# GpSimd's head sums over panel 8 wait for VectorE's low part of the first attended tile

## The chip, the cores and the metric

The kernel is one launch on all 8 cores of a Trainium2 chip. Each core computes 4 of the 32 images and writes its own part of the output. The metric is the device time in microseconds of the slowest core. The timed executions and the profiled one are of the same program.

## The reference, cut to what matters

```python
def reference(x, cls_tok, log_dt, Lambda, wq, wk, wv, wo, bases, alphas):
    h = tok_ref(log_dt, Lambda, x, 1024)            # (32, 128, 1024): sums of exp(dt*Lambda*pos)
    h = concatenate([cls_tok, h], axis=1)           # 129 rows for an image
    h = h + attn_ref(layernorm(h), wq, wk, wv, wo)  # 32 heads of 32, 8 key/value heads
    h = h + ffn_ref(layernorm(h), bases, alphas)    # W = sum_k alpha_k * bases_k, h @ W.T
    return h
```

Attention is causal, and within its first 128 positions every earlier position is kept. The first row (the class token) can attend only to itself, so its attention output is its own value vector, repeated for the heads of a group. That product with `wo` can be made with a `wo` whose rows are added up over the four heads of each group: these are the "head sums" of this case.

## The kernel before

A prelude makes the token rows and the feed-forward weights; it takes the first third of the time. Then comes the transformer part, which this case is about. Its work is written out by hand as one list of steps, `schedule()`, and every engine walks that same list and issues what it has to do for each step. So the order on an engine is fixed, and between engines only semaphores order anything.

The weights come in 14 panels of 256 columns: panel 0 for values, 1 for keys, 2 to 5 for queries, 6 to 9 for `wo`, 10 to 13 for the feed-forward part. SP loads panel n into `stage[n % 2]` (line 1009). ScalarE copies it into a high part (L1111), and VectorE (L1237, panels 2 to 8) or GpSimd (L1053, from panel 9 on) subtracts that to get the low part. A product is then three matmuls: high by high, high by low, low by high (L1318).

For the panels of `wo` GpSimd has one more step, `("sums", n)`: three additions of 128x512 over the four heads of each group, from `stage` into `wsum` (L1069). TensorE multiplies `wsum` with the class token's value in step `("oc", n - 6)` (L1386), and VectorE adds the product to `xc` (L1308). The next panel in the same stage buffer is loaded only when both the low part and the sums have read it.

Attention runs in 8 units (`UNIT`), each of one image and 16 heads. For unit u the steps are: `sc` (scores on TensorE L1412; VectorE adds the mask, L1260, and takes the row's extreme, L1264), `ex` (ScalarE, L1139), `t` (transposes L1423, copied by ScalarE L1151), `on` (VectorE adds the class token's exponential to the sums, L1270, and takes the reciprocal, L1272), `rb` (GpSimd spreads it to `recb`, L1080), `a` and `ac` (transposed by TensorE L1431, copied into `ob` by ScalarE L1121), `pv` (values, L1440), `am` (VectorE multiplies into `ob`, L1276), `al` (ScalarE makes the high part of the attended tile in `th`, L1128) and `tl` (VectorE makes its low part in `tl`, L1248, and increments `attended`). `ac` of the next unit overwrites `ob`, so it waits for `attended`. Steps `("o", ...)` multiply with the `wo` panels; VectorE adds them to `x` (L1303).

In the stretch of this case, VectorE also finishes the last query block: it makes the product with the cosine (L1204), a shuffle (L1205), the product with the sine (L1215), and adds both (L1217). This last addition releases the scores of unit 3. Its step is `("q", 7)`; `("tl", 0)` comes after it in the list. Both operands of L1215, L1217, L1237, L1248, L1270 lie in SBUF, as do those of the head sums. L1260, L1276, L1303 and L1308 read one operand from PSUM; L1264 reads only one.

GpSimd's order here is `("rb", 1)`, `("sums", 8)`, `("rb", 2)`, `("low", 9)`, `("sums", 9)`, `("rb", 3)`.

Of the kernel before, what the change touches and what calls it, by code (L numbers as in the profile page):

```python
# [44 lines left out]
V_PANEL, K_PANEL, Q_PANEL, O_PANEL, F_PANEL = 0, 1, 2, 6, 10  # L45
# [805 lines left out]
def place_of(panel):  # L851

    if panel < RING or panel == F_PANEL:
        return min(panel, RING)
    place = panel % RING if panel < F_PANEL else (panel - 1) % RING
    return {0: 1, 1: 0}.get(place, place)
# [11 lines left out]
def transformer(nc, mem, io, block):  # L868
# [16 lines left out]
    with ExitStack() as ctx:  # L885
# [79 lines left out]
        attended = sem("attended")  # L965
# [35 lines left out]
        @block.sync  # L1001
        def _(sp):
            load_rows(sp, mem, io, range(STEPS - 1, STEPS), xn[1], mem["rows_loaded"][1])
            for n in range(2, PANELS):

                sp.wait_ge(split_low, n - 1)
                need(sp, sum_ready, min(n - 2, F_PANEL - 1) - O_PANEL + 1)
                src = io["panels"][n] if n < F_PANEL else io["wf"][n - F_PANEL].rearrange("p i n -> p (i n)")
                sp.dma_start(stage[n % 2][:], src).then_inc(panel_loaded[n % 2], 16)
                if n == K_PANEL + 3:  # L1010
                    for b in range(NB):
                        sp.dma_start(x[:, b, :], io["x_tok"][:, b, :]).then_inc(x_loaded, 16)
            stores = 0
            for step in SEQ:
                if step[0] == "f":
                    sp.wait_ge(item_taken, ITEM[step] + 1)
                    _, p, b = step
                    sp.dma_start(io["out"][b, :, panel_cols(p)], x[:, b, panel_cols(p)]).then_inc(stored, 16)
                    stores += 1
                elif step[0] == "fc":  # L1020
                    sp.wait_ge(item_taken, ITEM[step] + 1)
                    sp.dma_start(io["out_cls"], xc[0:CW, 0:P]).then_inc(stored, 16)
                    stores += 1
            sp.wait_ge(stored, 16 * stores)

        def norm_rows(kind, tile):
            return slice(0, CW) if (kind, tile) == ("m", CLS) else slice(0, P)

        @block.gpsimd
        def _(pool):  # L1030
            pool.wait_ge(const_loaded, 48)
            for k in range(XK):
                pool.wait_ge(mem["tok_stored"][k], 16 * len(range(k, STEPS, XK)))
            pool.wait_ge(mem["rows_turned"], 6)
            for t in pr:
                nc.gpsimd.memset(t[:].rearrange("p (n k) -> p n k", k=TZ)[:, :, T:TZ], 0.0).then_inc(zeros_ready, 1)
            for step in SEQ:
                kind = step[0]
                if kind in STATS:
                    i = NORMS[STATS[kind], step[1]]  # L1040
                    rows = norm_rows(STATS[kind], step[1])
                    pool.wait_ge(var_ready, i + 1)
                    nc.gpsimd.tensor_tensor(rstd[i % 2][rows, :], mv[i % 2][rows, 1:2], minus_half[rows, :],
                                            ALU.pow).then_inc(rstd_ready, 1)
                if kind == "low" and step[1] not in VECTOR_SPLITS:
                    n = step[1]
                    pool.wait_ge(split_high, n + 1)

                    if n - 1 in VECTOR_SPLITS:
                        pool.wait_ge(split_low, n)  # L1050
                    for k in range(4):
                        c = slice(IC * PW // 4 * k, IC * PW // 4 * (k + 1))
                        last = nc.gpsimd.tensor_tensor(wl[place_of(n)].rearrange("p i n -> p (i n)")[:, c], stage[n % 2][:, c],  # L1053
                                                       wh[place_of(n)].rearrange("p i n -> p (i n)")[:, c].bitcast(F32),
                                                       ALU.subtract)
                    last.then_inc(split_low, 1)
                elif kind == "sums":
                    n = step[1]
                    pool.wait_ge(panel_loaded[n % 2], 16 * (n // 2 + 1))
                    if n - O_PANEL >= 2:  # L1060

                        pool.wait_ge(item_ready, ITEM["oc", n - O_PANEL - 2] + 1)
                    out = wsum[n % 2][:]
                    of_head = stage[n % 2][:].rearrange("p (k m n) -> p k m n", k=2, m=GROUPS)
                    for m in range(1, GROUPS):
                        done = sum_ready if m == GROUPS - 1 else sum_chain
                        if m > 1:
                            pool.wait_ge(sum_chain, (GROUPS - 2) * (n - O_PANEL) + m - 1)
                        nc.gpsimd.tensor_tensor(out, of_head[:, :, 0] if m == 1 else out, of_head[:, :, m],  # L1069
                                                ALU.add).then_inc(done, 1)  # L1070
                elif kind == "rb":
                    u = step[1]
                    pool.wait_ge(on_done, u + 1)

                    if u >= 1:
                        pool.wait_ge(spread_turned, u)
                    else:
                        pool.wait_ge(item_taken, ITEM["v", NB - 1] + 1)
                        pool.wait_ge(item_ready, ITEM["ckt",] + 1)
                    nc.gpsimd.tensor_copy(recb.rearrange("p (m j d) -> p m j d", m=4, j=4),  # L1080
                                          rec[u % 2][:].rearrange("p (j m) -> p m j", m=4).unsqueeze(3)
                                          .broadcast_to([P, 4, 4, HD])).then_inc(spread, 1)
                elif kind in ("k", "q") and step != LAST_ROPE:
                    r = ROPES[step]
                    if kind == "q":
                        pool.wait_ge(item_taken, ITEM[step] + 1)
                    else:
                        pool.wait_ge(key_ready, step[1] + 1)
                    both = lambda ap: ap.rearrange("p (b t) -> p b t", t=T)
                    sin = rope[:, 1:2, :].broadcast_to([P, NB, T])  # L1090
                    nc.gpsimd.tensor_tensor(both(rs[r % 2][:]), both(rs[r % 2][:]), sin, ALU.mult).then_inc(sin_done, 1)  # L1091
                    pool.wait_ge(sin_done, r + 1)
                    out = rotated(step)
                    nc.gpsimd.tensor_tensor(out, out, rs[r % 2][:],
                                            ALU.add if kind == "q" else ALU.subtract).then_inc(roped, 1)

        @block.scalar
        def _(act):
            for step in SEQ:
# [22 lines left out]
                elif kind == "al":  # L1122
                    kb = UNIT[step[1]][1]
                    act.wait_ge(divided, step[1] + 1)
                    if step[1] == 0:

                        act.wait_ge(item_ready, ITEM["q", 2 * GROUPS - 1] + 1)
                    nc.scalar.activation(parts_of(step)[0], source_of(step), ACT.Identity,  # L1128
                                         bias=vcol[:, kb:kb + 1]).then_inc(high_ready, 1)
                elif kind == "ex":  # L1130
                    _, u, j = step
                    par = u % 2
                    act.wait_ge(top_ready, 4 * u + j + 1)
                    if j == 0:

                        need(act, on_done, u - 1)
                    for m in range(4):
                        v = quarter_of(pr[par], j)[:, m, :]
                        last = nc.scalar.activation(v, v, ACT.Exp, scale=-1.0, bias=top[par][:, 4 * j + m:4 * j + m + 1],  # L1139
                                                    accum_out=sums[par][:, 4 * j + m:4 * j + m + 1])  # L1140
                    last.then_inc(exped, 1)
                    if j == 3:

                        need(act, on_done, u - 1)
                        nc.scalar.activation(ecls[par][:], top[par][:], ACT.Exp).then_inc(ecls_ready, 1)
                elif kind == "t":
                    _, u, j = step
                    act.wait_ge(pt_ready, 4 * u + j + 1)

                    need(act, pv_done, u)  # L1150
                    nc.scalar.activation(pt[j][:], pT[:], ACT.Copy).then_inc(pt_copied, 1)  # L1151
# [365 lines left out]
```

## Time and profile before

| | us |
|---|---|
| timed executions: median | 316.75 |
| timed executions: lowest | 316.34 |
| timed executions: highest | 340.6 |
| profiled execution, its own time | 314.95 |
| its span, from the first to the last instruction of the slowest core | 313.1 |
| spans of the cores | 307.9 to 313.1 |

Busy on the slowest core: TensorE 263.4 us (84% of the span), weight loads 237.5 (76%), VectorE 208.8 (67%), ScalarE 164.0 (52%), GpSimd 154.1 (49%). An engine's busy share is an average over stages; what one wait is worth is read where it happens. In the rows further down a time such as 176.49 is the start of an instruction in microseconds from the start of the span, and the number after it is how long it took.

### The profile page before, as it was taken

What the parts mean: (1) busy time and instruction counts of PE and PEld (TensorE: products, weight loads), DVE (VectorE), ACT (ScalarE), POOL (GpSimd) and SP (SyncE); (2) the same over time, 40 slices, a digit from 0 to 9 for tenths busy, and PEclk for the clock granted to TensorE, in tenths of its full rate; (3) what the DMA queues carried; (4) which work ended last, traced back from release to release, by engine and by line L of the source; (5) the groups of instructions that cost most, each with busy time, mean ns of one, the idle gap of its engine ahead of it and who ended that gap; (6) DMA issues with size and microseconds to landing.
All of it is one profiled execution on the core that took longest, in us unless ns stands there. A gap on an engine that the chain in (4) does not pass through costs nothing.

```text
span 313.1 us, 7669 instructions; the slowest of 8 cores (307.9 to 313.1 us)
## 1 busy us (share of the span) xinstructions
PE 263.4 (84%) x3084; PEld 237.5 (76%) x3084; DVE 208.8 (67%) x373; ACT 164.0 (52%) x446; POOL 154.1 (49%) x127
## 2 busy tenths in 40 slices
PE   0086539676599999999999789999998999999996
PEld 0086438575499988998786477877987899999996
DVE  1999978799844843565949998996897785321111
ACT  2899815287606040046787697877988634300000
POOL 3568999999820365850586619200010088650000
PEclk9998556799779999999999999999999999999999
DMA  4958988765572363301233003400000003411111
GB/s 117 361 159 304 333 287 268 226 225 145 130 227 116 147 258 134 136 0 30 107 134 136 0 1 137 136 2 0 3 1 2 0 13 130 180 39 50 43 43 52
DMA packets 17203, 37.66 MB, mean 120 GB/s; under 512 B 9840, under 2 KB 12432, under 8 KB 13840
## 3 DMA queue, kind: packets, MB, share of 16 engines
q1 hardware_dynamic: 15872, 28.76, 28.4%
q0 software_dynamic: 1152, 8.39, 7.7%
q8 instruction: 25, 0.41, 0.5%
q14 instruction: 10, 0.08, 0.1%
q10 hardware_dynamic: 144, 0.02, 0.1%
HBM read 24.57 MB, written 8.40 MB: 105 GB/s over the span
## 4 chain that ended last, share of the span: by engine, by line
PE 65%; DVE 11%; POOL 7%; ACT 5%; issue 5%; DMA 5%; SPq 0%; DVEq 0%; ACTq 0%; POOLq 0%
PE pI L1318 35%; PE pS L1318 17%; PE pT L1423 4%; PE pO L1440 2%; PE pS L1412 2%; DMA small<-in_small 2%; ACT pr L1139 2%; POOL work L416 2%; POOL C L385 2%; DMA x_tok<-xk 1%; DMA wfs<-x_tok 1%; POOL work L417 1%; PE pW L718 1%; PE pI L1352 1%; DVE tl L1248 1%
## 5 line engine op out<-in xcount | busy, mean ns | idle before, releaser
L1139 ACT ACTIVATE pr<-pr,top 128x128 f32<-128x128 f32 x128 | 49.7, 395 | 24.1 <-DVE top L1264 24.1
L1318 PE MATMUL pI<-w,th 128*128 128x256 f32 x208 | 39.2, 288 | 1.3 <-DVE x L1303 1.2
L698 PE MATMUL pW<-pick,base 128*128 128x32 bf16 x768 | 21.3, 184 | 21.5 <-POOL pick L367 16.8
L698 PEld LDWEIGHTS pW<-pick,base 128*128 128x128 bf16 x768 | 20.6, 102 | 22.1 <-POOL pick L367 16.9
L718 PE MATMUL pW<-work 128*64 128x64 f32 x512 | 21.2, 244 | 16.3 <-DVE work L680 8.5
L1303 DVE TENSOR_TENSOR x<-pI,x 128x256 f32<-128x256 f32 x37 | 15.4, 420 | 28.8 <-PE pI L1318 28.8
L1318 PEld LDWEIGHTS pI<-w,th 128*128 128x128 f32 x208 | 32.3, 191 | 2.7 <-DVE x L1303 1.5
L718 PEld LDWEIGHTS pW<-work 128*64 128x64 f32 x512 | 19.2, 156 | 18.0 <-issue 15.7
L1091 POOL TENSOR_TENSOR rs<-rs,rope 128x512 f32<-128x512 f32 x9 | 15.5, 1724 | 32.4 <-DVE rs L1205 19.2
L1318 PE MATMUL pI<-w,tl 128*128 128x256 f32 x104 | 29.4, 282 | 0.0
L1318 PE MATMUL pI<-wh,th 128*128 128x256 f32 x96 | 28.3, 295 | 0.0
L1151 ACT ACTIVATE pt<-pT 128x512 f32<-128x512 f32 x32 | 18.9, 590 | 15.9 <-PE pT L1423 12.7
L1318 PE MATMUL pI<-wh,tl 128*128 128x256 f32 x96 | 27.1, 283 | 0.0
L1318 PE MATMUL pI<-wl,th 128*128 128x256 f32 x96 | 27.1, 283 | 0.0
L1139 ACT ACTIVATION_READ_ACCUMULATOR pr<-pr,top 128x1 f32 x128 | 24.7, 193 | 0.0
L1080 POOL COPY last_tokens<-rec 128x512 f32<-128x512 f32 x8 | 6.8, 855 | 35.4 <-DVE rec L1272 35.4
L1264 DVE TENSOR_REDUCE top<-pr 128x4 f32<-128x516 f32 x32 | 22.1, 691 | 1.1
L1260 DVE TENSOR_TENSOR pr<-pS,mask 128x512 f32<-128x512 f32 x32 | 21.6, 674 | 1.6 <-PE pS L1412 1.6
L1423 PE MATMUL pT<-ident,pr 128*128 128x128 f32 x128 | 19.8, 277 | 3.2 <-ACT pt L1151 3.0
L1318 PEld LDWEIGHTS pI<-wh,th 128*128 128x128 f32 x96 | 18.3, 191 | 3.4 <-issue 3.4
L1318 PE MATMUL pI<-th,w 128*128 128x512 f32 x64 | 20.8, 396 | 0.0
L1318 PEld LDWEIGHTS pI<-w,tl 128*128 128x128 f32 x104 | 19.8, 191 | 0.0
(245 smaller groups left out, 778.1 us busy)
## 6 DMA issues: line engine op xcount, KB each, us to landing
stage<-in_panels SPq DMA_DIRECT2D x10, 1024.0 KB, 5.4
base<-in_bases POOLq DMA_DIRECT2D x8, 1024.0 KB, 9.3
wf<-wfs SPq DMA_DIRECT2D x4, 1024.0 KB, 7.0
stage<-wf SPq DMA_DIRECT2D x4, 1024.0 KB, 5.0
x<-x_tok SPq DMA_DIRECT2D x4, 512.0 KB, 8.8
out_tokens<-x SPq DMA_DIRECT2D x16, 128.0 KB, 1.9
x_tok<-xk SPq DMA_DIRECT2D x10, 128.0 KB, 3.8
wfs<-x_tok SPq DMA_DIRECT2D x2, 512.0 KB, 3.9
```

Of the source, the lines that this page charges most:

```text
L385: G_.tensor_tensor(t[:], t[:], mpart("C"), ALU.mult).then_inc(scaled, 1)
L698: last = nc.tensor.matmul(pW[n % 2 if n < LATE else 1][:, i, OB * b:OB * (b + 1)], base[n % NBASE][:, b, P * i:P * (i + 1)], pick[:, NPART ...
L718: last = nc.tensor.matmul(pK[i % 2][64 * r:64 * r + NB * NA, q * NBT:(q + 1) * NBT], G[u][:, h * NB * NA:(h + 1) * NB * NA], b[u][:, h * N ...
L1080: nc.gpsimd.tensor_copy(recb.rearrange("p (m j d) -> p m j d", m=4, j=4), rec[u % 2][:].rearrange("p (j m) -> p m j", m=4).unsqueeze(3) .b ...
L1091: nc.gpsimd.tensor_tensor(both(rs[r % 2][:]), both(rs[r % 2][:]), sin, ALU.mult).then_inc(sin_done, 1)
L1139: last = nc.scalar.activation(v, v, ACT.Exp, scale=-1.0, bias=top[par][:, 4 * j + m:4 * j + m + 1], accum_out=sums[par][:, 4 * j + m:4 * j ...
L1151: nc.scalar.activation(pt[j][:], pT[:], ACT.Copy).then_inc(pt_copied, 1)
L1260: V_.tensor_tensor(v, four(pS[j]), mask[:].unsqueeze(1).broadcast_to([P, 4, T]), ALU.add).then_inc(masked, 1)
L1264: V_.tensor_reduce(tops(top[par], j), with_zero(pr[par], j), AX.X, ALU.min).then_inc(top_ready, 1)
L1303: V_.tensor_tensor(res, bank[:, 0:PW], res, ALU.add).then_inc(item_taken, 1)
L1318: last = nc.tensor.matmul(out, lhs(a, i), rhs(b, i), start=(i == blocks.start and k == 0), stop=(i == blocks.stop - 1 and k == 2))
L1423: last = nc.tensor.transpose(pT[:, m * T:(m + 1) * T], pr[u % 2][:, c:c + T], ident[:])
```

## The change

Before the head sums of panel 8 (`O_PANEL + 2`), GpSimd waits until `attended` is 1, which is when VectorE has made the low part of the first attended tile. Nothing else is changed: no instruction is added to or taken from an engine's work, and the sums of panels 6, 7 and 9 have no such wait.

```diff
                 elif kind == "sums":
                     n = step[1]
                     pool.wait_ge(panel_loaded[n % 2], 16 * (n // 2 + 1))
+                    if n == O_PANEL + 2:
+
+                        pool.wait_ge(attended, 1)
                     if n - O_PANEL >= 2:
 
                         pool.wait_ge(item_ready, ITEM["oc", n - O_PANEL - 2] + 1)
```

GpSimd's program around the sums of panel 8, before. The first COPY is `("rb", 1)`, the `wsum` rows are the sums of panel 8, the second COPY is `("rb", 2)`, the next four instructions are `("low", 9)`:

```order
L1080 COPY last_tokens<-rec 128x512 [waits spread_turned,on_done]
L1069 TENSOR_TENSOR wsum<-stage 128x512 [waits item_ready,panel_loaded0]
L1069 TENSOR_TENSOR wsum<-wsum,stage 128x512 [waits sum_chain] x2
L1080 COPY last_tokens<-rec 128x512 [waits spread_turned,on_done]
L1053 TENSOR_TENSOR w<-stage,w 128x512 [waits split_low,split_high]
```

The same place in the changed program, where the lines below the edit have numbers that are higher by 3:

```order
L1083 COPY last_tokens<-rec 128x512 [waits spread_turned,on_done]
L1072 TENSOR_TENSOR wsum<-stage 128x512 [waits item_ready,attended,panel_loaded0]
L1072 TENSOR_TENSOR wsum<-wsum,stage 128x512 [waits sum_chain] x2
L1083 COPY last_tokens<-rec 128x512 [waits spread_turned,on_done]
L1053 TENSOR_TENSOR w<-stage,w 128x512 [waits split_low,split_high]
```

No row has moved; the first sum has one more semaphore to wait for.

## Rows read from the trace of the kernel before

**Rows 1.** Median span and granted TensorE clock of the cores of each die.
```profile
die 0 (median of its cores): 311.5 us, clock 0.951
die 1 (median of its cores): 310.7 us, clock 0.959
```
**Rows 2.** The chain that ended last, in order of time: start, us, what.
```profile
174.92 1.19 DVE QT L1217
...
176.49 1.77 DVE tl L1248
...
179.08 1.07 PE pO L1440 x8
...
189.68 1.93 ACT pr L1139 x11
```
**Rows 3.** VectorE's timeline: start, us, instruction, count, idle time before and releaser.
```profile
174.19 0.69 DVE L1215 TENSOR_TENSOR rs<-rs,rope 128x512 f32<-128x512 f32 x1
174.92 1.65 DVE L1217 TENSOR_TENSOR QT<-QT,rs 128x512 f32<-128x512 f32 x1
176.49 1.75 DVE L1248 SCALAR_TENSOR_TENSOR tl<-ob,vcol,th 128x512 fp32r<-128x512 f32 x1
...
182.75 0.16 DVE L1270 TENSOR_TENSOR ecls<-sums,ecls 128x16 f32<-128x16 f32 x1
```
**Rows 4.** GpSimd's timeline, the same columns.
```profile
173.03 1.27 POOL L1069 TENSOR_TENSOR wsum<-stage 128x512 f32<-128x512 f32 x1
174.38 3.32 POOL L1069 TENSOR_TENSOR wsum<-wsum,stage 128x512 f32<-128x512 f32 x2
183.27 0.61 POOL L1080 COPY last_tokens<-rec 128x512 f32<-128x512 f32 x1 [5.57 <-DVE rec L1272]
187.15 5.48 POOL L1053 TENSOR_TENSOR w<-stage,w 128x512 fp32r<-128x512 f32 x4 [3.27 <-DVE w L1237]
192.59 1.26 POOL L1069 TENSOR_TENSOR wsum<-stage 128x512 f32<-128x512 f32 x1
193.94 2.67 POOL L1069 TENSOR_TENSOR wsum<-wsum,stage 128x512 f32<-128x512 f32 x2
```
**Rows 5.** Line 1248 on core 5, then core 0: ns, least/median/most.
```profile
L1248 DVE SCALAR_TENSOR_TENSOR tl<-ob,vcol,th x8: 743/744/1755, 176.5 to 254.5; 128x512 fp32r<-128x512 f32 x8
L1248 DVE SCALAR_TENSOR_TENSOR tl<-ob,vcol,th x8: 742/744/1752, 174.5 to 252.5; 128x512 fp32r<-128x512 f32 x8
```
**Rows 6.** VectorE's timeline beside GpSimd's work on panel 9.
```profile
184.72 2.28 DVE L1237 TENSOR_TENSOR w<-stage,w 128x2048 fp32r<-128x2048 f32 x1
...
188.25 0.74 DVE L1248 SCALAR_TENSOR_TENSOR tl<-ob,vcol,th 128x512 fp32r<-128x512 f32 x1
...
189.88 0.69 DVE L1260 TENSOR_TENSOR pr<-pS,mask 128x512 f32<-128x512 f32 x1 [0.23 <-PE pS L1412]
190.61 0.69 DVE L1264 TENSOR_REDUCE top<-pr 128x4 f32<-128x516 f32 x1
...
194.05 1.20 DVE L1270 TENSOR_TENSOR ecls<-sums,ecls 128x16 f32<-128x16 f32 x1
```
**Rows 7.** ScalarE's timeline around the first attended tile.
```profile
175.29 0.71 ACT L1128 ACTIVATE th<-ob,vcol 128x512 fp32r<-128x512 f32 x1
...
178.34 0.60 ACT L1121 ACTIVATE ob<-pO 128x512 f32<-128x512 f32 x1 [1.85 <-DVE tl L1248]
```
**Rows 8.** TensorE's timeline in the same stretch, and the class token's next product.
```profile
174.99 1.05 PE L1386 MATMUL pI<-wsum,ctop 128*32 128x256 f32 x4
176.62 1.17 PE L1412 MATMUL pS<-KT,QT 32*128 32x128 f32 x32 [0.58 <-DVE QT L1217]
177.72 0.66 PE L1423 MATMUL pT<-ident,pr 128*128 128x128 f32 x4
...
184.05 1.05 PE L1386 MATMUL pI<-wsum,ctop 128*32 128x256 f32 x4
```
**Rows 9.** Windows: length; busy us of PE, PEld, DVE, ACT, POOL; clock, DMA, GB/s.
```profile
260.00:290.00 30.00, 30.00 (x265) 29.99 (x264) 9.27 (x18) 4.93 (x4) 15.72 (x13) 1.00 0.24 85
```

## The prediction

> **What bounds the kernel now.** I read the spans first: the two dies differ by 0.8 us, and both show the same granted clock within 0.01 [rows 1]. So no disturbed die hides what is read on the slowest core, core 5. Next comes the chain that ended last. Over most of the transformer part it is TensorE; in one stretch behind the change's place it is busy for 30.00 of 30 us [rows 9]. But at 175 us, just where panel 8's head sums run, the chain leaves TensorE: VectorE's last query addition L1217, then the low part L1248, then ScalarE's copy into `ob`, then TensorE's value product L1440 at 179.08 [rows 2, 7]. That is the only stretch which the changed wait can touch directly, so the whole question is what these links become.
>
> The reader is to see two durations there that don't fit. L1248 took 1.75 us at 176.49, while its median over eight is 0.744 and its least 0.743 [rows 3, 5]. L1217 took 1.65 us, while L1215, of the same shape and with two operands in SBUF as well, took 0.69 just ahead of it [rows 3]. GpSimd was in its second and third head sum of panel 8 at that time: they start at 174.38 and take 3.32 us together, where the same two for panel 9 took 2.67 [rows 4]. So all of them are stretched together: the two VectorE instructions by 0.96 and 1.01 us, GpSimd's two by 0.65. Core 0 has the same single long L1248 of 1.75 us [rows 5], so it isn't a chance of one core.
>
> **What the change does, step by step.** It removes no work and adds none. It holds the three sums from 173.03 until L1248 is done. A wait that is already met costs nothing visible beside them; the first sum waits for three semaphores in place of two.
>
> *L1217.* With GpSimd idle I give it L1215's 0.69. It ends at 174.92 + 0.69 = 175.61 and no longer at 176.57.
>
> *L1248.* It also needs the high part from ScalarE, which ends at 175.29 + 0.71 = 176.00 [rows 7]; until now that was hidden behind L1217. Allowing 0.03 for the start, L1248 runs from 176.03 to 176.03 + 0.74 = 176.77. Before, it ended at 176.49 + 1.75 = 178.24. So `attended` comes 1.47 us earlier; of the 0.96 + 1.01 = 1.97 us of stretching, 0.50 is eaten by the wait for ScalarE.
>
> *ScalarE's copy into `ob`.* It was released by L1248 and started 0.10 after its end [rows 7]; now 176.87. ScalarE had been idle for 1.85 us ahead of it, so it is free from 176.49 on and no bound.
>
> *TensorE.* The scores of unit 3 waited 0.58 us for L1217 [rows 8]. Their predecessor is the class token's product at 174.99; the following matmul can start about 0.98 after that start (1.05 less the 0.07 by which the scores, 176.62 + 1.17, overlap the transposes at 177.72), so at 175.97, 0.65 earlier. Scores take 1.10 from start to the next start (176.62 to 177.72), the transposes L1423 about 0.58 (0.66 less some 0.08 of overlap), so TensorE is free for L1440 at 175.97 + 1.10 + 0.58 = 177.65. From ScalarE's side, L1440 followed the `ob` copy's start by 179.08 - 178.34 = 0.74 [rows 2, 7], so 176.87 + 0.74 = 177.61. The later of both counts: 177.65 in place of 179.08, a gain of **1.43 us**. Both bounds come out together, so the next thing late is TensorE itself.
>
> *Behind that.* From 179.08 each engine works off one fixed list and waits only for others that have shifted by the same 1.43 us. The next load to be released is panel 10's; it waits for the sums of panel 8, but also for panel 8's low part, L1237, which ends at 184.72 + 2.28 = 187.00, in the new time 185.57 [rows 6]. Much of the rest is dense TensorE work [rows 9], and I see nothing there that could give back a shift. So the 1.43 us should reach the end of every core.
>
> *What the delayed sums cost.* Their own work is 1.26 + 2.67 with 0.09 between (panel 9's: 192.59 to 196.61, 4.02 us) [rows 4]. Started at about 176.85 they end at 180.87. Who waits for them: the class token's product at 184.05, in the new time 182.62 [rows 8], which leaves 1.7 us; `("rb", 2)` behind them on GpSimd, released by VectorE at 183.27, in the new time 181.84 [rows 4], which leaves 0.97 us; and the load of panel 10, held by L1237 until 4.7 us after them. So nothing waits for them, and I cost the delay at nothing. If that cover went, each microsecond past 181.84 would delay the spread reciprocal by as much.
>
> *What they now run beside.* From 176.85 to 180.87 VectorE has L1308, twice the mask addition L1260 and the maximum L1264, and L1303. The same kinds beside GpSimd's four subtractions for panel 9 (187.15 to 192.63, two SBUF operands like the sums) took, for L1260 and L1264, 0.69 each [rows 4, 6], and of the two others each reads one operand from PSUM as L1260 does. So I cost them at nothing; the most that one could be held is the 1.04 us of L1270 below, and it would then only use up VectorE's room ahead of L1303. The first VectorE instruction that could be stretched is L1270, at 182.75, in the new time 181.32: 0.45 us behind the end of the sums. Panel 9's sums did hit it: 1.20 in place of 0.16 [rows 3, 6]; that collision stays as it is.
>
> **Row against rule.** The rows give a stretch of 1.01 us for L1248. The Trainium skill, page "SBUF — State Buffer", section "Who interferes with whom", says that VectorE with two SBUF inputs and GpSimd reading SBUF exclude each other, and that the later one to issue blocks fully until the other has finished. By that rule L1248 would have waited from 176.49 to the last sum's end at 177.70 and run 0.74 from there, to 178.44; the row ends at 178.24, so the trace agrees but for 0.2 us. By the rule the gain on VectorE would be 178.44 - 176.77 = 1.67, and TensorE's bound of 1.43 would still decide. The rule also says that one SBUF input doesn't contend, which would keep the new neighbours free as the rows show them.
>
> **The rivals.**
> - *Full gain as worked out, 1.43 us* (bounds 1.0 to 1.97, the last if ScalarE's and TensorE's bounds were no bounds). Chance 0.74.
> - *Part of it only, 0.3 to 1.0, say 0.6 us.* L1217 and L1248 get short, but the scores gain just TensorE's 0.58 us of waiting, or the dense part behind gives some back, where ScalarE's run of exponentials ends late. For it: at 189.68 the chain runs over eleven instructions of ScalarE's exponentials [rows 2]. Against it: those all hang on work that shifts along. Chance 0.13.
> - *No change, 0 us.* The stretching isn't from GpSimd, or L1248's 0.74 at 188.25 beside GpSimd's work on panel 9 [rows 6] is the rule and 1.75 had another cause. For it: exactly that row. Against: GpSimd's four took 5.48 there, against 4 times 1.27 = 5.08 at the duration of an undisturbed sum, so there GpSimd paid. Chance 0.08.
> - *Slower, by up to 1.05 us.* The sums come too late: if L1248 stayed long and ended at 178.24, they would run from 178.3 to 182.3, and if they last 0.45 us longer than panel 9's they meet L1270 at 182.75, which then takes 1.20 in place of 0.16, with the reciprocal, `("rb", 2)` and the next mask addition behind it. It decides from a last sum that ends after 182.75. For: L1270 shows that price in panel 9's sums. Against: it needs L1248 unrelieved. It gives 316.0 against the profiled execution's 314.95. Chance 0.05.
>
> **How the numbers follow.** The profiled execution took 314.95 us (span 313.1 and 1.85 around it). Less 1.43 that is 313.5. The median of the timed runs is 1.8 above the profiled one and the lowest 1.4 above; I forecast a median of timed runs, 316.75 - 1.43 = **315.3 us**. The range: 316.34 - 1.97 = 314.4 at the fast end, and 0.4 more for the scatter that median and lowest show, so 314.0; at the slow end the cases "part" and "no change" give 316.2 and 316.75, so 317.0. That leaves out the slower case and the tails. About 2%, 6.3 us, is what a measurement of this kernel can tell from no change. No case comes near it: faster 0.01, same 0.98, slower 0.01.
>
> **What would show it.** In the changed kernel's profile: the first L1217 (now L1220) at 0.7 us and the first L1248 (now L1251) at 0.74, with the median unchanged; GpSimd's sums of panel 8 starting right after it and lasting 4.0 us; `ob` copied 1.4 to 1.5 us earlier relative to the query product ahead; the 0.58 us of TensorE's wait for scores gone; `("rb", 2)` still released by VectorE's reciprocal; L1270 at 0.16. The prediction is wrong if L1248 is still above 1 us, if the sums end after `rec`, or if a new gap in the 180 to 200 us stretch takes back what the first one gave.

## The result, and the profile after

| | before | changed |
|---|---|---|
| median of 18 timed executions, us | 316.8 | 314.36 |
| lowest, us | 314.45 | 312.5 |
| profiled execution, its own time, us | 314.95 | 312.5 |
| its span on the slowest core, us | 313.1 | 310.6 |

The ratio is 0.9927, with a 95% interval from 0.9906 to 0.9949: some 2.3 us faster, within 2% and inside the forecast range of 314.0 to 317.0. Forecast were 1.43 us less and a median of 315.3. The figures of the kernel before in the first part are those of three timed executions; with all eighteen its lowest is 314.45 and no longer 316.34. One or two executions of each kernel show a much lower clock on one die and about 340 us; the ratio leaves such runs out.

The slowest core of this profile is core 3. The transformer part starts on it at a slightly different time, so the places are compared by an offset of 0.98 us: ScalarE's high part and the class token's product, which nothing of the change reaches, come 0.98 us earlier than on core 5 before (174.31 and 174.01 here, 175.29 and 174.99 there [rows 7, 8]). VectorE's timeline of the changed kernel, where line numbers are higher by 3, answers to [rows 3]:

```profile
173.22 0.69 DVE L1218 TENSOR_TENSOR rs<-rs,rope 128x512 f32<-128x512 f32 x1
173.95 0.69 DVE L1220 TENSOR_TENSOR QT<-QT,rs 128x512 f32<-128x512 f32 x1
175.05 0.75 DVE L1251 SCALAR_TENSOR_TENSOR tl<-ob,vcol,th 128x512 fp32r<-128x512 f32 x1 [0.41 <-ACT th L1131]
...
180.35 0.17 DVE L1273 TENSOR_TENSOR ecls<-sums,ecls 128x16 f32<-128x16 f32 x1
```

Both stretched instructions are short now: the query addition 0.69 us after 1.65, the low part 0.75 after 1.75. In its place stands a new wait of 0.41 us for ScalarE's high part. ScalarE's timeline shows that high part and the copy into `ob`:

```profile
174.31 0.71 ACT L1131 ACTIVATE th<-ob,vcol 128x512 fp32r<-128x512 f32 x1
175.90 0.60 ACT L1124 ACTIVATE ob<-pO 128x512 f32<-128x512 f32 x1 [0.40 <-DVE tl L1251]
```

GpSimd's timeline, which answers to [rows 4]:

```profile
175.94 1.28 POOL L1072 TENSOR_TENSOR wsum<-stage 128x512 f32<-128x512 f32 x1 [3.86 <-issue]
177.30 2.66 POOL L1072 TENSOR_TENSOR wsum<-wsum,stage 128x512 f32<-128x512 f32 x2
180.86 0.61 POOL L1083 COPY last_tokens<-rec 128x512 f32<-128x512 f32 x1 [0.91 <-DVE rec L1275]
```

The sums start 0.14 us after the end of the low part (175.80) and take 4.02 us in all. The spread reciprocal behind them still waits 0.91 us for VectorE, so it is not the sums that hold it. And the chain that ended last doesn't leave TensorE between 174.08 and 177.7, where it ran over VectorE and ScalarE before; this is the counterpart of [rows 2]:

```profile
174.08 0.98 PE pI L1389 x4
175.06 1.10 PE pS L1415 x32
176.17 0.59 PE pT L1426 x4
176.76 1.00 PE pO L1443 x8
```

TensorE's own timeline has the class token's product, the scores and the value product (the chain cuts off where two instructions overlap, so its times differ a little):

```profile
174.01 1.05 PE L1389 MATMUL pI<-wsum,ctop 128*32 128x256 f32 x4
174.99 1.17 PE L1415 MATMUL pS<-KT,QT 32*128 32x128 f32 x32
176.69 1.06 PE L1443 MATMUL pO<-pt,V 128*32 128x512 f32 x8
```

To measure what this is worth apart from the rest of the kernel, I take the distance from the first to the last transpose of normalized rows on one core, in the view of one source line (the two times joined by "to"). It covers the transformer part but for its end: what comes behind it takes between 42.3 and 43.0 us on every core in the profiled executions of all kernels here. Before, on core 5:

```profile
L1352 PE MATMUL pS<-ident,xn x16: 272/272/273, 93.2 to 270.7; 128*128 128x128 f32 x16
```

and in the changed kernel, on core 3:

```profile
L1355 PE MATMUL pS<-ident,xn x16: 272/272/273, 92.2 to 268.3; 128*128 128x128 f32 x16
```

That is 177.5 us before and 176.1 after: 1.4 us, the forecast 1.43 within what the rows resolve. On the other cores it is 177.4 or 177.5 before and 176.0 or 176.1 after, and nothing is given back behind it. Called D, it is the measure of all experiments below, since the part ahead of it scatters much more: in the one profiled execution of the changed kernel the transformer part starts between 87.4 and 92.2 us on the eight cores, and between 88.0 and 93.2 in that of the kernel before.

### The profile page after: what moved, and what is told of

It reads as the page before. It is cut to its first block, busy times and chain, and to the rows that moved or that the text cites. A ratio compares the mean times of both kernels' runs of the same rounds, so it can differ in the third digit from the quotient of the medians.

```text
span 310.6 us, 7669 instructions; the slowest of 8 cores (305.8 to 310.6 us)
## 1 busy us (share of the span) xinstructions
PE 263.6 (85%) x3084; PEld 238.0 (77%) x3084; DVE 206.9 (67%) x373; ACT 163.7 (53%) x446; POOL 151.9 (49%) x127
## 4 chain that ended last, share of the span: by engine, by line
PE 69%; DVE 11%; POOL 8%; issue 6%; ACT 4%; DMA 2%; DVEq 0%; ACTq 0%; POOLq 0%
PE pI L1321 35%; PE pS L1321 17%; PE pT L1426 4%; PE pW L718 3%; PE pS L1415 2%; PE pO L1443 2%; POOL work L416 2%; POOL work L417 2%; ACT pr L1142 2%; DMA logdt<-in_log_dt 2%; PE pW L698 2%; POOL C L385 2%; PE pI L1355 1%; PE pI L1389 1%; DVE work L680 1%
## 5 line engine op out<-in xcount | busy, mean ns | idle before, releaser
L718 PE MATMUL pW<-work 128*64 128x64 f32 x512 | 22.9, 258 | 14.3 <-DVE work L680 8.3
L718 PEld LDWEIGHTS pW<-work 128*64 128x64 f32 x512 | 21.1, 170 | 15.9 <-issue 12.8
```

The source lines that it names most:

```text
L718: last = nc.tensor.matmul(pK[i % 2][64 * r:64 * r + NB * NA, q * NBT:(q + 1) * NBT], G[u][:, h * NB * NA:(h + 1) * NB * NA], b[u][:, h * N ...
```

## The experiments

**The changed kernel again.** Nothing is edited; the question is the 0.9 us by which the measured gain exceeds 1.43.

> The changed kernel once more, unchanged. The measure beside the time is the distance D from the first to the last transpose of normalized rows on TensorE (line 1352 of the kernel before), which covers the whole transformer part on one core: 177.5 us before (93.2 to 270.7 on core 5). Theory (GpSimd's sums no longer hold VectorE's two instructions): D is 1.4 us shorter, 176.1, and the time ratio is about 0.9955 from that alone. The measured ratio of 0.9927 asks for 0.9 us more, outside this part. If that is real and belongs to the changed kernel, it comes back here, ratio 0.993; if it was scatter of the prelude, the ratio lies nearer to 0.9955.

The ratio was 0.9956 (0.9928 to 0.9984), D 176.0 or 176.1 us on the eight cores. So the part that the theory explains came back in full, and the rest doesn't show. The interval would still hold 0.993, so the ratio of this run alone doesn't settle it. The mean span over all eight cores, in the executions that the ratio counts, went from 311.0 to 309.6 us, which is 1.4 less.

**A wait that is met at once.** This asks whether the additional instruction, and not the delay, has an effect.

```diff
-                        pool.wait_ge(attended, 1)
+                        pool.wait_ge(item_ready, 1)
```

> The same extra wait at the same place, but for a semaphore value that was reached some 80 us earlier (item_ready, 1), so the program has the same instructions and the sums run when they did before. Theory: D 177.5 us as before, the first L1248 again 1.75 us, L1217 1.65 us, ratio 1.000. Rival (one more wait in the program shifts the code and gives the extra 0.9 us in the prelude): ratio 0.997 with D 177.5.

The ratio was 1.0021 (1.0002 to 1.0040), so there is no gain. VectorE's timeline of this kernel shows the old durations:

```profile
175.44 1.64 DVE L1220 TENSOR_TENSOR QT<-QT,rs 128x512 f32<-128x512 f32 x1
177.01 1.75 DVE L1251 SCALAR_TENSOR_TENSOR tl<-ob,vcol,th 128x512 fp32r<-128x512 f32 x1
```

and its two sums take 3.34 us again:

```profile
174.87 3.34 POOL L1072 TENSOR_TENSOR wsum<-wsum,stage 128x512 f32<-128x512 f32 x2
```

D is 177.4 or 177.5 us on the eight cores, as before. So neither the instruction nor a shift of the code speeds the transformer part up; the delay does. That the interval lies just above 1 with an unchanged D also shows how much two measurements can differ in time by something outside D.

**Waiting for the query addition only.** This frees the first of the two stretched instructions and not the second.

```diff
-                        pool.wait_ge(attended, 1)
+                        pool.wait_ge(roped, ROPES[LAST_ROPE] + 1)
```

> The sums of panel 8 wait for VectorE's last query addition (roped, its last value) and not for the low part of the attended tile. Theory of the held port: L1217 takes 0.69 us, but the first sum starts right at its end, some 0.35 us ahead of L1248, and holds that to about 1.4 us; ScalarE's copy into ob comes 0.7 us earlier than before, not 1.45, so D is 176.8 us, ratio about 0.998. Rival (only the collision with L1217, on the way to the scores, costs anything): D 176.1 us, as in the changed kernel.

D was 176.7 to 176.9 us on the eight cores, as expected if a GpSimd addition holds the low part too (176.8), and not 176.1. The ratio was 0.9972 (0.9938 to 1.0007). VectorE, and then GpSimd:

```profile
177.15 0.69 DVE L1220 TENSOR_TENSOR QT<-QT,rs 128x512 f32<-128x512 f32 x1
178.25 1.54 DVE L1251 SCALAR_TENSOR_TENSOR tl<-ob,vcol,th 128x512 fp32r<-128x512 f32 x1 [0.41 <-ACT th L1131]
```

```profile
177.97 1.27 POOL L1072 TENSOR_TENSOR wsum<-stage 128x512 f32<-128x512 f32 x1 [2.71 <-issue]
179.32 2.96 POOL L1072 TENSOR_TENSOR wsum<-wsum,stage 128x512 f32<-128x512 f32 x2
```

The first sum starts 0.28 us ahead of the low part and ends at 179.24; the low part ends at 179.79, 0.55 after that. So both stretches matter, and freeing the first one alone was worth 0.7 of the 1.4 us.

**GpSimd busy, but only writing.** No wait is added. In place of the second and third addition GpSimd fills memory, so the class token's attention output is wrong in a quarter of its columns, and with it its final row.

```diff
+                        if n == O_PANEL + 2 and m > 1:
+                            nc.gpsimd.memset(xn[m - 2][:], 0.0)
+                            nc.gpsimd.memset(out, 0.0).then_inc(done, 1)
+                            continue
```

> No added wait; in panel 8's sums the first addition stands, and in place of the second and third GpSimd fills memory with a constant (for each, one fill of 128x1024 and one of 128x512), so it is busy at the same place but only writes, and one quarter of the class token's output is wrong. Theory (what is held is the reading side of memory that GpSimd's additions and VectorE's two-operand instructions share): L1217 and L1248 take 0.69 and 0.74 us although GpSimd is busy, D 176.0 us, ratio 0.9955. Rival (a busy GpSimd holds VectorE whatever it does): at least one of the two is stretched as far as the fills last, D between 176.5 and 177.5.

D was 175.9 or 176.0 us on the eight cores, the ratio 0.9935 (0.9897 to 0.9973). GpSimd's fills and VectorE's two instructions, from two timelines of the same core:

```profile
175.51 0.95 POOL L1070 MEMSET xn<- 128x1024 f32 x1
176.40 0.52 POOL L1071 MEMSET wsum<- 128x512 f32 x1
176.98 0.95 POOL L1070 MEMSET xn<- 128x1024 f32 x1
```

```profile
176.11 0.69 DVE L1221 TENSOR_TENSOR QT<-QT,rs 128x512 f32<-128x512 f32 x1
177.21 0.75 DVE L1252 SCALAR_TENSOR_TENSOR tl<-ob,vcol,th 128x512 fp32r<-128x512 f32 x1 [0.41 <-ACT th L1132]
```

The query addition runs beside the first two of these fills, and the low part beside the third, which still has 0.72 us to go when the low part issues. Neither is stretched. So it isn't a busy GpSimd that holds VectorE; the additions, which read their operands from memory, do, and the fills, which only write, don't. The Trainium skill states this in "SBUF — State Buffer", section "Who interferes with whom": VectorE with two SBUF inputs contends with a GpSimd instruction that reads SBUF, not with one that only writes it. The trace agrees, with 0.69 and 0.75 us here against 1.65 and 1.75.

**No sums at all.** Also without an added wait; GpSimd writes three tiny constants in place of the three additions, and the same part of the class token's row is wrong.

```diff
+                        if n == O_PANEL + 2:
+                            nc.gpsimd.memset(out[:, :, 0:1], 0.0).then_inc(done, 1)
+                            continue
```

> No added wait, and panel 8's three sums are left out: GpSimd only sets one element of each half to zero three times, at the old place, so one quarter of the class token's output is wrong. This is the ceiling: no collision and no delayed sums. Theory: D 176.0 us and the ratio of the changed kernel, 0.9955, since the delayed sums cost nothing there. Rival (the delayed sums cost something that hides in the gain): D below 175.8.

D was 176.0 us (175.9 on one core, 176.1 on another), the ratio 0.9955 (0.9928 to 0.9983). So the changed kernel has in D all that removing the sums could give, and the sums' 4.0 us at their new place cost nothing.

**Waiting later: the first maximum of unit 3.** How much room is there behind the sums?

```diff
-                        pool.wait_ge(attended, 1)
+                        pool.wait_ge(top_ready, 4 * FIRST_UNITS + 1)
```

> The sums of panel 8 wait still longer, until VectorE has made the first maximum of unit 3 (top_ready 13), about 1.65 us behind the first attended tile's low part. Theory: L1217 and L1248 stay short as in the changed kernel, but the sums now run until about 1.7 us later and meet L1270, which takes about 1.2 us in place of 0.17, with the next mask addition and the second spread reciprocal about 1.0 us late behind it: D 177.1 us, 1.0 longer than in the changed kernel, ratio about 0.999. Rival (L1270 is off the path, as VectorE has slack there): D 176.1 us.

The expectation missed: D stayed at 176.0 or 176.1 us and the ratio was 0.9959 (0.9930 to 0.9988). GpSimd's timeline, then VectorE's L1273, which was to be stretched:

```profile
179.09 1.29 POOL L1072 TENSOR_TENSOR wsum<-stage 128x512 f32<-128x512 f32 x1 [5.69 <-issue]
180.46 2.66 POOL L1072 TENSOR_TENSOR wsum<-wsum,stage 128x512 f32<-128x512 f32 x2
183.06 0.61 POOL L1083 COPY last_tokens<-rec 128x512 f32<-128x512 f32 x1
```

```profile
181.69 0.17 DVE L1273 TENSOR_TENSOR ecls<-sums,ecls 128x16 f32<-128x16 f32 x1
```

The sums did run across L1273, but it fell on the seam between the second and the third addition (180.46 + 1.30 = 181.76, so 0.07 us after its issue) and took its usual time. What a stretched L1273 would cost at this place is therefore not shown. The spread reciprocal came 0.9 us late (the reciprocal was done at 182.14, the copy started at 183.06 where it usually follows by some 0.06), and TensorE's next class-token product waited 0.25 us for the sums; both were made up before they reached the chain.

**Waiting later still: the second maximum.**

```diff
-                        pool.wait_ge(attended, 1)
+                        pool.wait_ge(top_ready, 4 * FIRST_UNITS + 2)
```

> The sums of panel 8 wait 1.2 us longer than in the kernel that waited for the first maximum of unit 3 (top_ready 14). There the class token's product already waited 0.25 us for them and nothing was lost. Theory of the slower rival: the sums now end about 1.4 us too late for that product and 2 us too late for the second spread reciprocal, L1270 meets the second addition and takes up to 1.2 us, and the low part L1237 meets the third: D 177.0 to 178, so most or all of the gain is gone. Rival (there is more room still): D 176.0.

D was 176.8 to 177.0 us on the eight cores, the ratio 1.0006 (0.9979 to 1.0032). So 0.9 us of the 1.4 are lost again, a little less than the 1.0 to 2.0 expected. TensorE's waits, then what GpSimd and VectorE did:

```profile
186.11 1.02 PE L1389 MATMUL pI<-wsum,ctop 128*32 128x256 f32 x4 [1.53 <-POOL wsum L1072]
188.63 0.66 PE L1434 MATMUL pO<-ident,last_tokens 128*128 128x128 f32 x4 [0.92 <-POOL last_tokens L1083]
```

```profile
185.91 2.67 POOL L1083 COPY last_tokens<-rec 128x512 f32<-128x512 f32 x1
```

```profile
185.22 2.90 DVE L1240 TENSOR_TENSOR w<-stage,w 128x2048 fp32r<-128x2048 f32 x1
```

The late third addition (184.70 to 185.96) holds VectorE's low part of panel 8 (2.90 us, before 2.28), and that in turn holds GpSimd's spread copy (2.67, usually 0.61). The chain that ended last runs over both:

```profile
184.70 1.26 POOL wsum L1072
185.96 2.63 POOL last_tokens L1083
...
188.63 0.66 PE pO L1434 x4
```

So late sums cost by a second collision and by TensorE's wait for the copy behind it, not by L1270 (here L1273), which took 0.16 us and again fell on a seam.

**The same remedy for panel 9's sums,** on top of the change:

```diff
+                        if n == O_PANEL + 3 and m == 2:
+                            pool.wait_ge(on_done, 4)
```

> The changed kernel, with one more wait: the second addition of panel 9's sums waits for VectorE's fourth reciprocal (on_done 4), so that L1270, which took 1.20 us there, isn't held. Theory: L1270 takes 0.17 us, VectorE has 1.0 us more, but the chain there runs over TensorE, so D stays 176.0 us, ratio 0.9955 as the changed kernel. Rival (each stretched VectorE instruction is worth its stretch): D 175.0 us, ratio 0.992, a version that beats both.

```profile
194.82 0.17 DVE L1275 TENSOR_TENSOR ecls<-sums,ecls 128x16 f32<-128x16 f32 x1
```

VectorE's timeline shows the instruction at 0.17 us after 1.20, and D is 175.9 to 176.1 us on the eight cores, not 175.0. The ratio was 0.9980 (0.9955 to 1.0006), no better than the changed kernel. In the changed kernel the stretched instruction issues at 191.65, and the chain that ended last is TensorE's there, without a gap:

```profile
191.71 2.87 PE pI L1321 x24
194.58 0.44 PE pT L1426 x4
195.02 0.98 PE pI L1389 x4
```

The added wait also makes GpSimd's spread copy start 2.7 us after the reciprocal's end (195.27 and 197.96), where it follows 1.0 us after it in the changed kernel; no wait of TensorE for it appears. The stretch of 1.04 us wasn't on the chain, and removing it was worth nothing.

## Why the prediction was right, and where it was not

**The mechanism, link by link.** With 0.98 us added to the times of core 3: the query addition ends at 175.62 (forecast 175.61), the low part runs from 176.03 to 176.78 (176.03 to 176.77), ScalarE's copy into `ob` starts at 176.88 (176.87), the scores at 175.97 (175.97), the value product at 177.67 (177.65), L1270 at 181.33 (181.32), the spread reciprocal at 181.84 (181.84). The sums run from 176.92 to 180.94 (176.85 to 180.87). The two new bounds, ScalarE's high part and TensorE itself, are where they were expected, and 0.5 us of the 1.97 us of stretch were indeed eaten by the wait for ScalarE.

**The size.** The term of 1.43 us measures 1.4 to 1.5 in D on every core. The first measurement's 2.3 us is more, and its interval (1.6 to 3.0 us) just leaves 1.43 out. The median of 314.36 lies 0.9 us below the forecast and only 0.4 above the fast end of the range, which was set for a gain of 1.97 us and some scatter; that it lies inside owes as much to that width as to the sum. Against a further effect of the change speak the repetition (0.9956, 1.4 us), the met wait (no gain), and the kernels whose D is also 176.0: 0.9935, 0.9955, 0.9959 and 0.9980. They scatter around 0.9955, which is 1.43 of 316.8, though their D is the same within 0.2 us. The medians point the same way: the changed kernel had 314.36 and then 314.35, while the kernel before had 316.8 in the first measurement and 315.41 and 315.27 beside the experiments. So the excess lies on the side of the kernel before, whose first median is the highest of its three. What varies most is ahead of D: it starts on the latest core at 92.2 us in one profiled execution of the changed kernel and at 94.6 in the other, with 42.3 to 42.7 us behind D on every core of both. I call the extra 0.9 us scatter of the prelude on these grounds; that no small part of it is real isn't shown.

**What was wrong.** The rival of a slower kernel said that it decides from a last sum that ends after L1270 issues, and then costs 1.04 us. Two kernels went past that point (in the first of them the last sum ended at 183.12 and the instruction issued at 181.69), and L1270 took 0.17 and 0.16 us: a row of additions isn't one closed hold, and an instruction that comes at a seam passes. The cost of late sums, 0.9 us, came from another place, VectorE's L1240 colliding with the third addition and TensorE's wait for the spread copy behind it, and only in the kernel where the sums started 3.3 us behind the end of the attended tile's low part (178.71 to 181.96); at 1.9 us (177.15 to 179.09) there was none. My 0.97 us of room ahead of the spread reciprocal was right as a distance, but the reciprocal's lateness cost nothing at first: in the kernel that waited for the first maximum the spread reciprocal was 0.9 us late and D unchanged.

The prediction also called L1248's 1.75 us "the same single long" one. [rows 5] give least, median and most and can't tell that; there is a second, shorter stretch of that line on core 5 before, beside GpSimd's subtractions for a later panel (250.96 to 256.91), and the changed kernel has it too (1.24 us at 252.08):

```profile
254.53 1.23 DVE L1248 SCALAR_TENSOR_TENSOR tl<-ob,vcol,th 128x512 fp32r<-128x512 f32 x1 [0.42 <-ACT th L1128]
```

It isn't on the chain, which is TensorE's from 250.6 to 259.0, so it takes nothing from the sum.

**The rivals.** "Part of it" fell with D; the wait for the query addition alone shows what it would have looked like, 0.7 us. "No change", with the row of a low part of 0.74 us beside GpSimd's work on panel 9, fell as well: that row is a seam case. GpSimd's first two subtractions one by one:

```profile
187.15 1.29 POOL L1053 TENSOR_TENSOR w<-stage,w 128x512 fp32r<-128x512 f32 x1 [3.27 <-DVE w L1237]
188.40 1.73 POOL L1053 TENSOR_TENSOR w<-stage,w 128x512 fp32r<-128x512 f32 x1
```

The low part at 188.25 was issued 0.19 us ahead of the end of the first one (188.44) and passed [rows 6]. The second one came after it and was the one to be held: 1.73 us in place of 1.29.

## What to carry to other kernels

Where a VectorE instruction with two operands in SBUF takes clearly longer than others of its shape (here 1.75 us against 0.74, and 2.90 against 2.28), look at what GpSimd reads at that moment; the held time is part of the instruction's duration and stands in no list of waits. If that instruction is on the chain and GpSimd's work is not, a semaphore wait can put GpSimd's work behind it. Price the next bound before you count the stretch: here 1.97 us of stretch gave 1.4. The stretch off the chain, in panel 9's sums, was worth nothing. And such work must not be put so late that it runs into the next long two-operand instruction on VectorE or makes its own readers late, which cost 0.9 us here.

## What the runs showed of the hardware that was not expected

The hold goes both ways. In the kernel before, the three sums and VectorE's instructions took turns. The product with the sine, issued at 174.19, held the second addition (174.38, 1.64 us in place of 1.29); that one held the query addition; and the query addition held the third addition (176.09, 1.60 us), which held the low part. The two additions' stretches are the 0.65 us by which 3.32 exceeds 2.67.

The hold is also shorter than a full wait. A held 128x512 instruction of VectorE ended 0.55 us after GpSimd's addition did (177.70 and 178.24 before, 179.24 and 179.79 with the wait for the query addition), on every core and in every kernel where it was held. Alone the low part takes 0.74 us and the query addition 0.69, so 0.19 and 0.14 us of them don't show. Of L1270 it is 0.13 us: at panel 9 before, it ended at 195.25, 0.03 us after GpSimd's addition (195.22), and takes 0.16 alone. So an instruction that issues less than this ahead of the end of GpSimd's shows no stretch: 0.74 us for the low part at 188.25 with 0.19 us of overlap, 0.17 us for L1270 with 0.07. Whether the hidden part is the instruction's start or something else isn't told by these runs.
